# A two-layer decoder on eight cores: the norm ahead of the quantised product by blocks, its row and column terms beside it, and matmuls of ones between small ones

## The chip, the cores and the metric

The kernel runs on all 8 cores of one Trainium2 chip. Each core computes 64 rows of the output of one launch and exchanges nothing with the others. The metric is the device time in microseconds (us) of the slowest core.

## The reference

Two layers of a decoder, on x of 2 x 256 x 512 with a context of 2 x 512 x 512. Every block's input is a layer norm of the running x, and its output is added to x:

```python
# layer 0
a = causal_attention(ln(x), Wq, Wk, Wv)        # 32 heads of 16, 16 key/value heads, no output product
x = x + a
x = x + matmul(fake_quant(ln(x)), fake_quant(ctx))   # (round(v / s + z) clipped to 0..255, - z) * s
h = ln(x)
x = x + h + gelu(ternary_linear(rms_norm(h)))  # activations on 8 bits by row, weights -1, 0, 1
# layer 1
x = x + (causal_attention_alibi(ln(x)) @ Wo + bo)
x = x + cross_attention(ln(x), ctx)            # 32 heads of 128, 8 key/value heads, keys of ctx and of ln(x)
x = x + lora_linear(ln(x))                     # router over 15 routes, 8 experts of rank 16
```

A layer norm subtracts the mean of a row, so a constant added to a whole row of x does not change what the norm gives.

## The kernel before

A core holds all 256 rows of its batch in SBUF: X is [128, T=2, 512], rows on the partitions. Up to the cross-attention each core does the work for all 256 rows; there it takes its own 64.

There is no scheduler. Each engine has a program written by hand (the blocks `sync`, `gpsimd`, `tensor`, `scalar`, `vector` from L1155 on), and semaphores order them. Inside the two self-attentions a0 and a1, the order is one list, made by `self_order` (L72): four groups g of eight heads, in each four steps j with scores for the maxima (`max`), scores for the exponentials (`exp`), probabilities times values (`pv`), and transposes (`turn_k`, `turn_q`, `turn_m` of the maxima, `turn_o` of the output). `A0_EXTRAS` (L151) hangs other work onto steps (g, j) of a0: `split` n turns piece n of the context and key/value weights into a high bf16 half (ACT, L733) and a low one (POOL, L739); `quantise_ctx` and `quantise_w` quantise the context and the ternary weights; `colsum` sums the quantised context over its rows. The functions `self_pe`, `self_act`, `self_pool` and `self_dve` each walk the whole list and issue their engine's part, so an item's place in the list fixes its place in four queues.

After a0 comes the quantised product m0. DVE computes the norm's statistics (`ln_stats`, L1072: `bn_stats`, `bn_aggr`, plus epsilon), POOL raises them to -0.5 (`ln_pool`, L1085), DVE folds norm and scale into one affine form (qa, qb, L1741 to L1743) and quantises to XQ (L1745 to L1751; ACT does the first step of one half, L1578). PE transposes XQ (L1334), ACT and DVE copy it back, PE sums its rows (L1340) and multiplies (L1345). The zero points give a term for each row (`rowc`) and one for each column (`colb`); DVE adds both to the product, multiplies by the scales and adds X:

```python
scalar_tensor_tensor(out=TMP[:, t, :], in0=S[t], scalar=rowc[:, t:t + 1], in1=colb[:], op0=ALU.add, op1=ALU.add)
scalar_tensor_tensor(out=X[:, t, :], in0=TMP[:, t, :], scalar=qc[:, 2:3], in1=X[:, t, :], op0=ALU.mult, op1=ALU.add)
```

Then come the next norm and the ternary block f0. Around these, PE does projections of keys and values for the cross-attention, listed in `STRETCHES` (L176): two before the XQ transposes (stretch 0, lines L956 to L958 under "turn"), four and a transpose before those of f0 (stretch 1). Each projection is 12 matmuls of 512 columns in bf16 (high, low and mixed halves). f0's activations are transposed in L1356, its GELU is added in L1805, and its weights are put into XT (as WQN) by POOL in L1266, behind `ln_pool` 1. The weights of a1 are split in `weights_high` (ACT, L751) and `weights_low` (POOL, L757); set 0 of them right behind m0.

`warm_up` (L1305) issues matmuls of a [128, 128] bf16 tile of ones with itself, repeated to 512 columns, into a PSUM bank nobody reads. Before, it stands at the program's start and near its end.

## Time and profile before

| what | us |
|---|---|
| three runs: median (lowest to highest) | 327.75 (312.78 to 342.0) |
| the profiled execution | 314.12 |
| its longest span, core 1 | 312.3 |
| its shortest span, core 4 | 307.0 |
| TensorE matmuls busy on core 1 | 283.9 (91%) |
| VectorE busy | 182.5 (58%) |
| ScalarE busy | 164.6 (53%) |
| GpSimd busy | 97.8 (31%) |

The engines are called PE (TensorE; PEld are its weight loads), DVE (VectorE), ACT (ScalarE), POOL (GpSimd) and SP (SyncE, which issues the transfers here). Times in a view start at the core's first instruction. A row of a timeline has the start, the time, the engine, the line of the kernel, the instruction, what it writes and reads, the shapes, the count, and in brackets how long the engine was idle before it and what ended that. Tiles carry the name of the buffer that holds them: "room", "kv", "HIGH" and "LOW" in SBUF, "pair", "turn" and "acc" in PSUM. Busy PE includes modelled ends of pipelined matmuls: in a run of them, the distance of the starts counts. The granted clock is a share of 2.4 GHz.

### The profile page before, as it was taken

What the parts mean: (1) busy time and instruction counts of PE and PEld (TensorE: products, weight loads), DVE (VectorE), ACT (ScalarE), POOL (GpSimd) and SP (SyncE); (2) the same over time, 40 slices, a digit from 0 to 9 for tenths busy, and PEclk for the clock granted to TensorE, in tenths of its full rate; (3) what the DMA queues carried; (4) which work ended last, traced back from release to release, by engine and by line L of the source; (5) the groups of instructions that cost most, each with busy time, mean ns of one, the idle gap of its engine ahead of it and who ended that gap; (6) DMA issues with size and microseconds to landing.
All of it is one profiled execution on the core that took longest, in us unless ns stands there. A gap on an engine that the chain in (4) does not pass through costs nothing.

```text
span 312.3 us, 6089 instructions; the slowest of 8 cores (307.0 to 312.3 us)
## 1 busy us (share of the span) xinstructions
PE 283.9 (91%) x2374; PEld 157.1 (50%) x2374; DVE 182.5 (58%) x387; ACT 164.6 (53%) x331; POOL 97.8 (31%) x152
## 2 busy tenths in 40 slices
PE   6998699997779978779999999999989999999995
PEld 2534365454234544445555556554556676666542
DVE  3565856983869784667744027146556667666122
ACT  1144555547245862655556615547766766687311
POOL 3119390462855965430005113610500000000000
PEclk9788979999959999999999999988999999999999
DMA  6975899920000000000290008560023599222000
GB/s 173 223 276 167 286 314 340 217 73 3 0 2 0 0 0 1 2 2 2 100 293 16 2 0 222 195 256 2 1 79 115 212 316 307 88 69 121 1 2 17
DMA packets 7514, 35.09 MB, mean 112 GB/s; under 512 B 1342, under 2 KB 1726, under 8 KB 4798
## 3 DMA queue, kind: packets, MB, share of 16 engines
q1 hardware_dynamic: 7486, 34.71, 35.4%
q8 instruction: 19, 0.31, 0.4%
q14 instruction: 9, 0.07, 0.1%
HBM read 34.58 MB, written 0.13 MB: 111 GB/s over the span
## 4 chain that ended last, share of the span: by engine, by line
PE 69%; DVE 15%; ACT 4%; DMA 4%; issue 3%; POOL 2%; SPq 1%; DVEq 0%; ACTq 0%; POOLq 0%
PE acc L956 5%; PE acc L1469 5%; PE acc L957 5%; PE acc L958 5%; DVE nmax L898 4%; DMA qs<-in_m_scales 4%; PE turn L956 4%; PE turn L1402 4%; PE turn L958 3%; PE turn L957 3%; PE turn L623 3%; PE turn L1439 3%; PE pair L547 3%; PE acc L688 3%; PE pair L715 2%
## 5 line engine op out<-in xcount | busy, mean ns | idle before, releaser
L898 DVE TENSOR_REDUCE nmax<-pair 128x4 f32<-128x1024 f32 (+1 forms) x24 | 29.2, 1223 | 18.7 <-PE pair L547 18.6
L794 ACT ACTIVATE room<-pair 128x768 f32<-128x768 f32 x32 | 25.7, 812 | 26.9 <-PE pair L547 26.8
L739 POOL TENSOR_TENSOR LOW<-kv,HIGH 128x256 bf16<-128x256 f32 x40 | 26.3, 691 | 40.0 <-ACT HIGH L733 40.0
L1628 ACT ACTIVATE room<-pair,xnb,cq 128x768 f32<-128x768 f32 x16 | 16.0, 999 | 13.6 <-DVE xnb L1846 13.5
L1300 POOL TENSOR_TENSOR cq<-ssq,neghalf 128x2 f32<-128x2 f32 x8 | 5.6, 701 | 51.0 <-DVE ssq L1835 51.0
L757 POOL TENSOR_TENSOR room<-room 128x256 bf16<-128x256 f32 x24 | 16.1, 707 | 16.8 <-ACT room L751 16.8
L1063 POOL TENSOR_SCALAR ssk<-ssk 128x4 f32<-128x4 f32 x12 | 2.8, 232 | 52.3 <-ACT room L1024 51.8
L592 PE MATMUL turn<-kv,XT 128*128 128x512 f32 x32 | 17.6, 696 | 0.7 <-DVE room L862 0.7
L1844 DVE TENSOR_REDUCE xmx<-pair 128x1 f32<-128x768 f32 x16 | 15.2, 953 | 4.7 <-PE pair L958 4.7
L1642 ACT COPY room<-turn 128x1024 bf16<-128x1024 bf16 x16 | 16.2, 1016 | 2.7 <-PE turn L1439 2.5
L1856 DVE SCALAR_TENSOR_TENSOR room<-room,xri 128x768 bf16<-128x768 f32 x16 | 16.1, 1014 | 2.8 <-ACT room L1635 2.7
L623 PE MATMUL turn<-identb,room 128*128 128x128 bf16 x176 | 14.4, 234 | 2.5 <-DVE room L862 1.3
L1469 PE MATMUL acc<-room 128*64 128x512 f32 x64 | 15.5, 605 | 0.6 <-ACT room L1649 0.6
L623 PEld LDWEIGHTS turn<-identb,room 128*128 128x128 bf16 x176 | 11.8, 105 | 7.4 <-issue 3.7
L1635 ACT ACTIVATE room<-room,xri 128x768 bf16<-128x768 f32 x16 | 14.9, 947 | 0.0
L1439 PE MATMUL turn<-identb,room 128*128 128x128 bf16 x192 | 14.4, 219 | 0.2 <-DVE room L1863 0.2
L1024 ACT ACTIVATE room<-room 128x128 f32<-128x128 f32 x48 | 14.2, 298 | 0.2
L644 PE MATMUL pair<-room 64*128 64x128 bf16 x192 | 9.7, 220 | 4.7 <-ACT room L787 1.8
L890 DVE COPY room<-turn 128x512 f32<-128x512 f32 x14 | 9.6, 689 | 7.2 <-PE turn L623 7.0
L688 PE MATMUL acc<-room 128*32 128x256 f32 (+1 forms) x256 | 13.7, 332 | 0.1
L1439 PEld LDWEIGHTS turn<-identb,room 128*128 128x128 bf16 x192 | 12.0, 98 | 3.3 <-ACT room L1642 1.9
L956 PE MATMUL acc<-room,kv 128*128 128x256 bf16 x48 | 13.1, 273 | 0.0
(286 smaller groups left out, 710.2 us busy)
## 6 DMA issues: line engine op xcount, KB each, us to landing
room<-in_x_wq SPq DMA_DIRECT2D x8, 1024.0 KB, 6.7
room<-in_x_wo SPq DMA_DIRECT2D x8, 1024.0 KB, 7.2
kv<-in_wkv SPq DMA_DIRECT2D x8, 512.0 KB, 13.8
room<-in_a_w SPq DMA_DIRECT2D x4, 768.0 KB, 16.0
kv<-in_a_w SPq DMA_DIRECT2D x2, 512.0 KB, 7.9
kv<-in_a_w SPq DMA_DIRECT2D x1, 1024.0 KB, 14.5
kv<-in_ctx_t SPq DMA_DIRECT2D x2, 512.0 KB, 14.6
kv<-in_ctx_n SPq DMA_DIRECT2D x1, 1024.0 KB, 6.8
```

The source lines that it names most:

```text
L592: mm = nc.tensor.matmul(bank[:, 0:nw * P].rearrange("p (m f) -> p m f", m=nw), XT[:, c, t * P:(t + 1) * P], W0[:, st, c, :, :], start=(c = ...
L623: mm = nc.tensor.transpose(TBb[b][:, o:o + P], src[:, t, pr * 2 * EXT:(pr + 1) * 2 * EXT], identb[:])
L688: mm = nc.tensor.matmul(OB[g % 2][j * VW:(j + 1) * VW, cols + kt * P:cols + T * P], VX[:, st % 3, kt * HG + 4 * half + j, :], PE32[:, (4 * ...
L739: sub = nc.gpsimd.tensor_tensor(LOW[:, at_], STG[:, n % STAGES, o:o + STEP], HIGH[:, at_], ALU.subtract)
L794: nc.scalar.activation(PE32[:, q % RING], pair[f % 2][:].rearrange("p (h k) -> p h k", h=2)[:, :, 0:WID], ACT.Exp).then_inc(s.exps.sem, 1)
L898: nc.vector.tensor_reduce(dst, pair[f % 2][:].rearrange("p (e x k) -> p e x k", e=2, k=w), AX.X, ALU.max, negate=True).then_inc(s.max.sem, 1)
L956: nc.tensor.matmul(dst, high, mhigh, start=start, stop=False)
L957: nc.tensor.matmul(dst, high, mlow, start=False, stop=False)
L958: return nc.tensor.matmul(dst, low, mhigh, start=False, stop=stop)
L1439: mm = nc.tensor.transpose(TBb[b][:, o:o + P], src[:, h % 2, j, (2 * i + kk) * P:(2 * i + kk + 1) * P], identb[:])
L1469: mm = nc.tensor.matmul(OB[1][half * ROWS:(half + 1) * ROWS, :], OT[:, h % 2, o:o + ROWS], WOs[h % 3][:, 2 * half + j, :], start=(h == 0 a ...
L1642: nc.scalar.copy(PXT[:, (3 * h + i) % 6].rearrange("p k a n -> p (k a n)"), TBb[x_bank(("pt", h, i))]).then_inc(x_pta, 1)
```

## The change

Six edits:

1. `A0_EXTRAS`: the split of a1's weight set 0 (`split_w` 0) moves into a0 at (2, 0), and POOL's last step on f0's weights (`quantise_w` 2) to (3, 2).
2. `A0_PADS`, `A1_PADS` and calls of `warm_up`: 46 matmuls of ones at 17 places, 18 inside a0, 13 inside a1, 4 + 6 + 2 from a0's end to the product m0, and 3 ahead of stretch 3.
3. `block_stats`: the norm ahead of m0 takes its statistics by blocks of 128 columns as each group of heads is added to X. Block g - 1 is done behind group g; the last block, and the aggregation over all four, in `ln_stats` 1.
4. `colb` is multiplied by the scales in a0 and added to X beside PE's transposes of XQ. X then takes the scaled product in one operation.
5. The row term leaves this place: the norm that follows removes a row's constant. It is added to X with the GELU in f0.
6. The copy of one half of XQ's transposes stands ahead of the value residue of stretch 0 on DVE.

```diff
@@ A0_EXTRAS
-    (1, 3): [("quantise_ctx", 1), ("split", 6)], (2, 0): [("weight_abs",), ("quantise_ctx", 2)],
+    (1, 3): [("quantise_ctx", 1), ("split", 6)], (2, 0): [("weight_abs",), ("quantise_ctx", 2), ("split_w", 0)],
-    (3, 1): [("quantise_w", 1)], (3, 3): [("split", 8), ("split", 9)],
+    (3, 1): [("quantise_w", 1)], (3, 2): [("quantise_w", 2)], (3, 3): [("split", 8), ("split", 9)],
+A0_PADS = {
+    ("turn_m", 0): 2, ("exp", 0, 0): 1, ("max", 1, 1): 2, ("max", 1, 2): 2, ("exp", 0, 2): 2,
+    ("exp", 3, 3): 1, ("pv", 3, 1): 2, ("turn_o", 3): 6,
+}
+A1_PADS = {("turn_q", 0): 2, ("max", 0, 0): 4, ("part", ("project", 2, 0), 0): 3, ("turn_q", 1): 1, ("max", 1, 0): 3}
@@ self_pe
+                if item in s.pads:
+                    warm_up(s.pads[item], spare)
@@ self_pool
+                elif item == ("quantise_w", 2):
+                    pool.wait_ge(w_q, 2)
+                    pool.wait_ge(*s.proj(G // na * T))
...
@@ self_dve, turn_o and colsum
+                        if g > 0:
+                            block_stats(dve, s, g - 1)
...
+                    dve.wait_ge(small_evac, s.smalls.index(item) + 1)
+                    steps.mark(nc.vector.tensor_scalar(colb[:], colb[:], qc[:, 2:3], None, ALU.mult))
@@ ln_stats
+        def block_stats(dve, s, g):
+            dve.wait_ge(*s.done(g + 1))
+            f0 = (g % s.na) * 2 * P + (g // s.na) * P
+            for t in range(T):
+                nc.vector.bn_stats(blst[:, t, g, :], X[:, t, f0:f0 + P]).then_inc(ln_stat, 1)
...
+            if n == 1:
+                block_stats(dve, a0, G - 1)
@@ tensor
             self_pe(pe, a0)
+            warm_up(4, OB[1])
...
             pe.wait_ge(*a0.done(G))
+            warm_up(6, S[0])
             pe.wait_ge(m0_q, T)
...
             mm.then_inc(m0_turned, 1)
+            warm_up(2, S[0])
...
             ln_pe(pe, 3)
+            warm_up(3, S[3])
@@ vector
-            dve.wait_ge(*a0.done(G))
             ln_stats(dve, 1)
...
+            steps.wait()
+            dve.wait_ge(m0_q, T)
+            for t in range(T):
+                steps.mark(nc.vector.tensor_tensor(X[:, t, :], X[:, t, :], colb[:], ALU.add))
...
-            kv_dve(dve, STRETCHES[0][:1])
             dve.wait_ge(m0_turned, 1)
             nc.vector.tensor_copy(xqt[:, 256:512], S[3][:, 0:256]).then_inc(m0_xqt_d, 1)
+            kv_dve(dve, STRETCHES[0][:1])
             dve.wait_ge(m0_rows, 1)
-            steps(nc.vector.tensor_scalar(rowc[:], S[2][:, 0:T], qc[:, 3:4], None, ALU.mult))
+            steps.mark(nc.vector.tensor_scalar(rowc[:], S[2][:, 0:T], qc[:, 3:4], qc[:, 2:3], ALU.mult, ALU.mult))
...
-                nc.vector.scalar_tensor_tensor(out=TMP[:, t, :], in0=S[t], scalar=rowc[:, t:t + 1], in1=colb[:],
-                                               op0=ALU.add, op1=ALU.add).then_inc(m0_y, 1)
-                dve.wait_ge(m0_y, 2 * t + 1)
-                nc.vector.scalar_tensor_tensor(out=X[:, t, :], in0=TMP[:, t, :], scalar=qc[:, 2:3], in1=X[:, t, :],
+                nc.vector.scalar_tensor_tensor(out=X[:, t, :], in0=S[t], scalar=qc[:, 2:3], in1=X[:, t, :],
...
-                nc.vector.tensor_tensor(X[:, t, :], X[:, t, :], GEL[:, t, :], ALU.add).then_inc(f0_x, 1)
+                nc.vector.scalar_tensor_tensor(out=X[:, t, :], in0=X[:, t, :], scalar=rowc[:, t:t + 1], in1=GEL[:, t, :],
+                                               op0=ALU.add, op1=ALU.add).then_inc(f0_x, 1)
```

The lines of the changed kernel have other numbers: L984 to L986 are L956 to L958 there, L1339 is `warm_up`, L1367 the XQ transposes, L1379 the product, L753 and L771 POOL's subtractions, L861 its step on f0's weights, L1126 its power, L1793 DVE's copy of L1757.

PE between stretch 0 and stretch 1, before:

```order
L956 MATMUL turn<-HIGH 128x512
L957 MATMUL turn<-LOW,HIGH 128x512
L958 MATMUL turn<-HIGH,LOW 128x512
L1334 MATMUL pair<-identb,room 128x128 x8
L1340 MATMUL pair<-onesb,room 128x1 x8
L1345 MATMUL pair<-room 128x512 x8
L956 MATMUL acc<-HIGH 128x512
```

and now:

```order
L984 MATMUL turn<-HIGH 128x512
L985 MATMUL turn<-LOW,HIGH 128x512
L986 MATMUL turn<-HIGH,LOW 128x512
L1339 MATMUL pair<-onesb 128x512 x6
L1367 MATMUL pair<-identb,room 128x128 x8
L1339 MATMUL pair<-onesb 128x512 x2
L1374 MATMUL pair<-onesb,room 128x1 x8
L1379 MATMUL pair<-room 128x512 x8
L984 MATMUL acc<-HIGH 128x512
```

Six matmuls of ones stand ahead of the transposes and two behind them.

POOL from the middle of a0 to f0, before:

```order
L837 TENSOR_SCALAR kv<-kv,qsr,qs 128x512 x4
L739 TENSOR_TENSOR LOW<-kv,HIGH 128x256 x8
L844 TENSOR_SCALAR kv<-kv,wsc 128x512 x4
L739 TENSOR_TENSOR LOW<-kv,HIGH 128x256 x8
L1087 TENSOR_TENSOR lnrs<-lnve,neghalf 128x2
L1266 TENSOR_SCALAR XT<-kv 128x512 x4
L757 TENSOR_TENSOR room<-room 128x256 x6
L1087 TENSOR_TENSOR lnrs<-lnve,neghalf 128x2
L1272 TENSOR_TENSOR rrs<-msq,neghalf 128x2
```

and now:

```order
L852 TENSOR_SCALAR kv<-kv,qsr,qs 128x512 x4
L753 TENSOR_TENSOR LOW<-kv,HIGH 128x256 x4
L771 TENSOR_TENSOR room<-room 128x256 x6
L753 TENSOR_TENSOR LOW<-kv,HIGH 128x256 x4
L868 TENSOR_SCALAR kv<-kv,wsc 128x512 x4
L861 TENSOR_SCALAR XT<-kv 128x512 x4
L753 TENSOR_TENSOR LOW<-kv,HIGH 128x256 x8
L1126 TENSOR_TENSOR lnrs<-lnve,neghalf 128x2 x2
L1303 TENSOR_TENSOR rrs<-msq,neghalf 128x2
```

The six subtractions on a1's weights ("room") and the four steps on f0's ("XT") have left the stretch behind the power `lnrs`; they stand ahead of the last eight subtractions of pieces.

DVE from XQ to the next norm, before:

```order
L1751 TENSOR_SCALAR room<-room 128x512
L1754 TENSOR_SCALAR wqk<-wn 128x1
L979 TENSOR_TENSOR kv<-turn,kv 128x512
L1757 COPY room<-pair 128x256
L1759 TENSOR_SCALAR rowc<-pair,qc 128x2
L1763 SCALAR_TENSOR_TENSOR room<-pair,rowc,colb 128x512
L1766 SCALAR_TENSOR_TENSOR X<-room,qc,X 128x512
L1763 SCALAR_TENSOR_TENSOR room<-pair,rowc,colb 128x512
L1766 SCALAR_TENSOR_TENSOR X<-room,qc,X 128x512
```

and now:

```order
L1784 TENSOR_SCALAR room<-room 128x512
L1789 TENSOR_TENSOR X<-X,colb 128x512 x2
L1791 TENSOR_SCALAR wqk<-wn 128x1
L1793 COPY room<-pair 128x256
L1007 TENSOR_TENSOR kv<-turn,kv 128x512
L1796 TENSOR_SCALAR rowc<-pair,qc 128x2
L1800 SCALAR_TENSOR_TENSOR X<-pair,qc,X 128x512 x2
L1113 BN_STATS lnst<-X 128x6 x2
```

Two additions of `colb` stand ahead of the copy from "pair", the value residue ("kv") behind it, and of four operations on the product two are left.

## Rows read from the trace of the kernel before

**Rows 1.** Spans and granted clock of the cores, two of eight.

```profile
core 0: 311.4 us, clock 0.954
core 1: 312.3 us, clock 0.960
```

**Rows 2.** The page: granted clock by slices, chain by engine.

```profile
PEclk9788979999959999999999999988999999999999
...
PE 69%; DVE 15%; ACT 4%; DMA 4%; issue 3%; POOL 2%; SPq 1%; DVEq 0%; ACTq 0%; POOLq 0%
```

**Rows 3.** Windows of core 1: us, busy time by engine, clock.

```profile
core 1: us, PE busy (x) PEld busy (x) DVE busy (x) ACT busy (x) POOL busy (x), PEclk, DMA share, GB/s
...
87.00:94.00 7.00, 6.32 (x29) 2.52 (x27) 4.68 (x8) 3.44 (x4) 4.48 (x6) 0.52 0.01 2
```

**Rows 4.** Chain that ended last, core 1, 81 to 95 us: start, us, what.

```profile
81.58 0.72 POOL lnrs L1087
...
88.49 3.44 PE pair L1345 x8
...
94.33 0.22 PE acc L956
```

**Rows 5.** Timeline of core 1, 76 to 92 us: start, us, instruction, idle before.

```profile
76.24 5.24 POOL L739 TENSOR_TENSOR LOW<-kv,HIGH 128x256 bf16<-128x256 f32 x8 [6.77 <-ACT HIGH L733]
...
77.73 0.63 PE L699 MATMUL turn<-ident,room 128*128 128x128 f32 x4 [1.60 <-ACT room L801]
...
81.27 0.24 DVE L1081 TENSOR_SCALAR lnve<-lnmv 128x2 f32<-128x2 f32 x1
...
82.27 2.37 POOL L1266 TENSOR_SCALAR XT<-kv 128x512 bf16<-128x512 f32 x4
82.33 0.59 DVE L1741 TENSOR_SCALAR qa<-lnrs,qsr 128x2 f32<-128x2 f32 x1 [0.82 <-POOL lnrs L1087]
...
84.12 0.80 DVE L1745 TENSOR_SCALAR room<-X,qa,qb 128x512 f32<-128x512 f32 x1
...
86.78 0.66 PE L1334 MATMUL pair<-identb,room 128*128 128x128 bf16 x8 [2.18 <-DVE room L1751]
...
91.97 0.75 DVE L1763 SCALAR_TENSOR_TENSOR room<-pair,rowc,colb 128x512 f32<-128x512 f32 x1
```

**Rows 6.** Timeline of core 1, 98 to 104 us.

```profile
98.81 0.17 DVE L1780 TENSOR_TENSOR amx<-mab,rrs 128x2 f32<-128x2 f32 x1
...
99.61 0.49 DVE L1786 TENSOR_SCALAR room<-XN,ascl 128x512 f32<-128x512 f32 x1
...
103.66 0.61 PE L1356 MATMUL pair<-identb,room 128*128 128x128 bf16 x8
```

**Rows 7.** Timeline of core 0, 87 to 102 us.

```profile
87.48 1.89 PE L1345 MATMUL pair<-room 128*128 128x512 bf16 x8
...
92.14 1.27 DVE L1076 BATCH_NORM_STATS2 lnst<-X 128x6 f32<-128x512 f32 x2
...
101.12 0.62 PE L1356 MATMUL pair<-identb,room 128*128 128x128 bf16 x8 [0.82 <-DVE room L1791]
```

**Rows 8.** PE of core 1 in the first attention, 33 to 43 us.

```profile
33.01 0.64 PE L623 MATMUL turn<-identb,room 128*128 128x128 bf16 x8
...
37.60 0.40 PE L644 MATMUL pair<-room 64*128 64x128 bf16 x8 [0.82 <-DVE nmax L898]
...
40.39 2.72 PE L623 MATMUL turn<-identb,room 128*128 128x128 bf16 x24
```

**Rows 9.** PE of core 1 in the second attention.

```profile
125.52 0.40 PE L644 MATMUL pair<-room 64*128 64x128 bf16 x8 [1.19 <-ACT room L787]
```

**Rows 10.** Windows of core 0, columns as in rows 3.

```profile
123.00:127.00 4.00, 4.00 (x36) 1.75 (x33) 2.72 (x3) 2.16 (x3) 3.25 (x6) 0.57 0.00 0
...
203.00:218.00 15.00, 15.00 (x70) 7.80 (x69) 8.52 (x15) 9.14 (x23) 0.96 (x3) 0.81 0.26 87
```

**Rows 11.** The add of L1805 on core 1: ns min/median/max.

```profile
L1805 DVE TENSOR_TENSOR X<-X,room x2: 678/1089/1500, 108.2 to 109.6; 128x512 f32<-128x512 f32 x2
```

More of the change, by code:

```diff
@@ L441, in decoder_program, with __init__ @@
         class SelfAttention:
-            def __init__(self, n, na, extras, before=None):
-                self.na, self.order = na, self_order(na, extras)
+            def __init__(self, n, na, extras, pads, before=None):
+                self.na, self.order, self.pads = na, self_order(na, extras), pads
                 self.w_in = [sem(f"{n}_w_in{i}") for i in range(G // na)]
@@ L576, in fill_free @@
                         pe.wait_ge(*s.exps(4 * g + r + 1))
+            spare = OB[1] if s is a0 else S[3]
             for item in s.order:
                 kind = item[0]
+                if s is a1 and item == ("max", 0, 1):
+                    spare = OB[1]
+                    pe.wait_ge(*kv_emptied(kv_last(3, 4)))
+                if item in s.pads:
+                    warm_up(s.pads[item], spare)
                 if kind == "part":
@@ L701, in self_pe @@
                     mm.then_inc(s.o_turned.sem, 1)
+                    spare = OB[g % 2]
                 elif kind == "turn_att":
@@ L825, in self_pool @@
         def self_pool(pool, s):
+            na = s.na
             for item in s.order:
@@ L839, in self_pool @@
                     quantised.then_inc(ctx_q, 1)
+                elif item == ("quantise_w", 2):
+                    pool.wait_ge(w_q, 2)
+                    pool.wait_ge(*s.proj(G // na * T))
+                    quantised = WQN[:].rearrange("p c d -> p (c d)")
+                    for o in range(0, C * D, 2 * STEP):
+                        shifted = nc.gpsimd.tensor_scalar(quantised[:, o:o + 2 * STEP], FW[:, o:o + 2 * STEP], 1.0, -ROUND,
+                                                          ALU.mult, ALU.add)
+                    shifted.then_inc(w_q, 1)
                 elif item == ("quantise_w", 0):
@@ L1260, in _ @@
             ln_pool(pool, 1)
-            pool.wait_ge(w_q, 2)
-            pool.wait_ge(*a0.proj(G // a0.na * T))
-            quantised = WQN[:].rearrange("p c d -> p (c d)")
-            for o in range(0, C * D, 2 * STEP):
-                shifted = nc.gpsimd.tensor_scalar(quantised[:, o:o + 2 * STEP], FW[:, o:o + 2 * STEP], 1.0, -ROUND, ALU.mult,
-                                                  ALU.add)
-            shifted.then_inc(w_q, 1)
-            weights_low(pool, 0)
             ln_pool(pool, 2)
```

27 lines of the change are left out of this document (15 added, 12 removed).

## The prediction

> **What bounds the kernel now.** I read four views, in this order.
>
> First the cores. They run alone and the slowest one is the time: core 1 with 312.3 us, core 0 with 311.4 [rows 1]. The profiled execution took 314.12 us, 1.8 more than its longest span, and my sum is made against it. The three plain runs have a median of 327.75, but they spread from 312.78 to 342.0; the profiled execution lies by the lowest of them, and so does my forecast.
>
> Then the page. TensorE holds 69% of the chain that ended last, so its clock is time, and the clock by slices (of 7.8 us) has holes at the sixth and the twelfth [rows 2]. In the windows, core 1 has a granted clock of 0.52 from 87 to 94 us [rows 3], the 1.2 GHz level, right after a stretch in which PE sat idle 2.18 us ahead of the transposes of L1334 [rows 5].
>
> Then the chain between the two attentions. POOL's splits of pieces 8 and 9 (eight L739) run from 76.24 to 81.48 [rows 5]. Behind them in POOL's queue stands the power that the norm needs, L1087 at 81.58; after it come DVE's affine steps, the product L1345 (3.44 us for eight matmuls, 0.43 each), and projections that take 0.22 each once the clock is back [rows 4]. DVE had the variance at 81.51 (81.27 + 0.24) [rows 5]: the norm's statistics and POOL's splits end within 0.03 us of each other.
>
> Last, core 0, which had its full clock in this product: eight matmuls in 1.89 us, and yet its transposes L1356 came 13.64 us after L1345, having waited 0.82 us for DVE [rows 7]. Core 1 needed 103.66 - 88.49 = 15.17 [rows 4, 6]. So with a full clock the DVE chain of the second norm is the next bound, and the change shortens that one too.
>
> **The change part by part (core 1).**
>
> *Norm by blocks.* Two `bn_stats` over 512 columns leave the tail of the attention, four over 128 columns stand there (blocks 2 and 3). DVE gains a few tenths at most, and POOL's splits still end at 81.48 and release L1087. Worth 0. It would count only with the splits earlier, and they stay where they were. The six small ones inside the attention lie on DVE beside PE's work: 0.
>
> *POOL's list.* `quantise_w` 2 (four L1266, 2.37 us from 82.27) moves ahead of the splits, into the 6.77 us in which POOL idles before them [rows 5]. Now the three steps on 128x2 behind L1087 no longer run beside it. L1741 took 0.59 us there; its like L1780 took 0.17 without POOL, 0.20 with the wait [rows 5, 6]. From L1741 to L1745 it is 84.12 - 82.33 = 1.79, and will be 0.6: -1.2. L1745 took 0.80, its like L1786 0.49 [rows 5, 6]: -0.3. So XQ is ready 1.5 earlier.
> The Trainium skill (SBUF — State Buffer, "SBUF: two separate sides") states that DVE and GpSimd take a shared port pair in turn for a whole instruction. The rows above agree. By that rule the weight splits, moved to (2,0), would hold up DVE there in the same way, which is the next term.
>
> *Weight splits (1, 0) into (2,0).* One ACT cast and six POOL subtractions of about 0.65 (5.24 over 8 [rows 5]) now run while DVE bounds the attention. One or two DVE steps wait up to one such subtraction: 0 to +1.3, I take +0.4, the loss that L1741 shows. The extra multiplication of `colb` costs DVE 0.5 to 0.8 but PE has other work queued: 0, with +0.5 as its upper end.
>
> *Matmuls of ones.* 46 new ones, 0.22 each at full clock [rows 4], 10 us in all. Those put where PE already waits cost nothing: two or four each ahead of waits such as 0.82 (three such places) [rows 8], 1.60 with six [rows 5], 1.19 with four (five such places in the second attention, one of them at its start) [rows 9]. The rest of the free ones stand in gaps of the same kind. Those without a wait in front are paid. Two ahead of `turn_m` 0 (33.01, PE busy up to there [rows 8]) and one ahead of `exp` (0,0): +0.5. One ahead of `exp` (3,3): +0.2. One ahead of `turn_q` 1: +0.2. Six stand between the first key/value stretch and L1334: the stretch ends at 84.6 - the idle time of 2.18 ahead of 86.78 [rows 5] - and six take 1.3, so the transposes can't start before 85.9, where XQ would allow 85.3. That takes 0.6 of the 1.5 back: -0.9 remains. The bounds for the paid ones: 0 if all fit, and +3 if they run at 1.2 GHz.
>
> *What the clock gives.* In the first attention, 24 transposes take 2.72 us at half clock where eight take 0.64 at nearly full [rows 8]. The full rate would give 1.3 back, but `turn_m` 1 then waits for DVE's copy of its bank: -1.0 (0 to -1.5). For the product and the second projections, PE needs 8 and 48 matmuls of 0.22 and four transposes, 1.7 + 10.4 + 0.4 = 12.5 us from L1345 to L1356, where it took 15.17: -2.7, if DVE keeps up.
>
> *The terms beside the product.* DVE did two steps a row block, 0.75 for the first, about as much for the second [rows 5]. Now it does one. The first statistics start 2.5 us behind L1345 (1.73 for both products, 0.04 to start, one step of 0.75), where core 0 shows 4.66 [rows 7]. So DVE would allow L1356 at 13.64 - 2.16 = 11.5, under PE's 12.5: PE stays the bound. The addition of `colb` to X takes two steps between XQ and the copy of L1757, beside PE's transposes: 0, or +0.2 if the copy is late. The add of L1805 becomes an operation with two inputs and a scalar; its two took 0.68 and 1.50 [rows 11], the new one should lie at 0.75 to 1.1: 0, between -0.5 and +0.5.
>
> *Sum, core 1.* First attention +0.4 + 0.5 + 0.2 - 1.0 = +0.1; affine -0.9; L1345 to L1356 -2.7; second attention +0.2; together -3.3, span 309.0. Core 0 gets less from the product (13.64 to 12.5, -1.1) but had a clock of 0.57 from 123 to 127 us [rows 10], where the ones should give it 4 x 0.43 = 1.7 back: 0.1 - 0.9 - 1.1 - 1.7 + 0.2 = -3.4, 308.0. Core 1 stays slowest: 309.0 + 1.8 = **310.8 us**, 1.1% under 314.12. Two per cent, 6.3 us, is about what a measurement of this kernel can tell from no change.
>
> **The rivals.**
>
> *The clock doesn't follow.* The ones wait in idle gaps, and the clock falls all the same, some us later. For it: PE was 6.32 of 7 us busy from 87 to 94 [rows 3] at 0.52, so being busy does not bring it back at once. Against it: by 94.33 it was back [rows 4], after no more than steady work. Then the -1.0 and -2.7 are lost and the rest stays: +1.1 - 0.9 + 0.2 = +0.4, 314.5 us.
>
> *Everything fits.* No pad is paid, the affine gain counts with its 1.5, the first attention gives 1.5, and the stretch from 203 to 218 us at 0.81, which core 0 shows [rows 10], does not come on any core (2.4 us by the price below). -1.5 - 1.5 - 2.7 - 2.4 = -8.1: 306.0 us. Against it: the two pads at 33.01 have no gap in front of them.
>
> *The 0.81 level spreads (the slower side).* Beside the two levels the rows show 0.81 for 15 us [rows 10]. If the denser TensorE work made it last, each us at 0.81 would cost 1/0.81 - 1 = 0.235 of PE's share of the chain, 0.69 [rows 2]: 0.16 us. To turn -3.3 into more than +6.3 it takes 9.6 / 0.16 = 60 us more of it; from the first pads (33 us) to the first projections of the second attention is 85 us. With 85 us: -3.3 + 13.6 = +10.3, 324.4 us. Against it: 46 matmuls are 10 us in a span of 312.
> The Trainium skill (TensorE: Matmul & The Clock Gate, "Part 1: The HAM clock gate") says that a current limit takes a whole die to 13/16 of the clock once three of its cores run dense matmuls, and that operands of all ones don't trip it. The 0.81 agrees with the level; the second half would speak for harmless pads, which no row here shows.
>
> **How the numbers follow.** Forecast 0.62 (own range 308.5 to 313), clock doesn't follow 0.16, everything fits 0.15, slower side 0.07. Faster by over 2% (under 307.8) comes from "everything fits" and a little of the forecast's edge: 0.16. Slower by over 2% (over 320.4) is the last: 0.07. Within 2% is the rest, 0.77. The range reaches from 305.5, past "everything fits", to 316.0, past "clock doesn't follow" with its unpaid bounds (+1.3 for DVE beside POOL).
>
> **What the next profile would show.** Right: on core 1, no window at 1.2 GHz from 38 to 43 and from 79 to 94 us; L1345's successor with eight matmuls in about 1.9 us; 12.5 us from there to the f0 transposes, without a wait of PE for DVE; the three 128x2 steps at about 0.2 each; L1087's successor still released by POOL's own splits at about 81.5; core 0 at full clock from 123 to 138. Wrong: half clock left in these places, PE idle ahead of the product's transposes, DVE steps of 0.6 at 60 to 65 us that PE waits for, or POOL's splits starting later than 76.4.

## The result and the profile after

The changed kernel took 309.08 us (median of 7 runs, 308.76 to 310.69), the kernel before 311.94 us beside it (median of 4 runs, 310.34 to 312.78): a ratio of 0.990, 95% interval 0.988 to 0.993. That is 1% faster, within the 2% called no change. Forecast: 310.8, range 305.5 to 316.0, "within 2%" at 0.77. In some executions, of this and of other kernels below, one die's cores ran at a lower clock; those times are left out, and stages are read from the other cores.

The profiled execution took 309.93 us. Its spans and clocks, three cores of eight:

```profile
core 0: 308.1 us, clock 0.991
core 1: 304.8 us, clock 0.994
...
core 5: 307.7 us, clock 0.997
```

The page (of core 0, the slowest now; [rows 2] are of core 1), clock by slices and the chain by engine:

```profile
PEclk9979999999999999999999999999999999999998
...
PE 55%; DVE 19%; issue 11%; ACT 7%; DMA 4%; POOL 2%; SPq 1%; POOLq 0%; DVEq 0%; ACTq 0%
```

The holes at the sixth and twelfth slices are gone. The 7 in the third is a half-clock stretch near 20 us, which cores 0 and 7 alone show. The windows of core 1 against [rows 3], columns as there:

```profile
16.00:33.00 17.00, 15.59 (x116) 7.30 (x114) 11.42 (x17) 7.99 (x11) 10.08 (x16) 1.00 0.56 188
...
87.00:94.00 7.00, 7.00 (x34) 3.23 (x33) 6.46 (x20) 3.73 (x18) 2.97 (x5) 1.00 0.00 0
203.00:218.00 15.00, 13.76 (x75) 7.22 (x73) 9.48 (x18) 11.44 (x32) 4.59 (x6) 1.00 0.01 2
```

and of core 0, which had 0.57 there before [rows 10]:

```profile
123.00:127.00 4.00, 4.00 (x44) 2.01 (x43) 3.59 (x4) 2.31 (x3) 3.10 (x5) 1.00 0.00 0
```

The timeline of core 1, 73 to 98 us, answers to [rows 5, 6]:

```profile
73.56 5.25 POOL L753 TENSOR_TENSOR LOW<-kv,HIGH 128x256 bf16<-128x256 f32 x8 [1.83 <-ACT HIGH L747]
...
78.14 0.70 DVE L1120 TENSOR_SCALAR lnve<-lnmv 128x2 f32<-128x2 f32 x1
...
78.91 0.71 POOL L1126 TENSOR_TENSOR lnrs<-lnve,neghalf 128x2 f32<-128x2 f32 x1
...
79.65 0.23 DVE L1774 TENSOR_SCALAR qa<-lnrs,qsr 128x2 f32<-128x2 f32 x1 [0.82 <-POOL lnrs L1126]
...
80.38 0.55 DVE L1778 TENSOR_SCALAR room<-X,qa,qb 128x512 f32<-128x512 f32 x1
...
81.75 1.46 PE L1339 MATMUL pair<-onesb 128*128 128x512 bf16 x6
...
83.05 0.61 PE L1367 MATMUL pair<-identb,room 128*128 128x128 bf16 x8
...
84.08 0.41 DVE L1793 COPY room<-pair 128x256 f32<-128x256 f32 x1
...
84.64 0.34 PE L1374 MATMUL pair<-onesb,room 128*128 128x1 bf16 x8 [0.55 <-DVE room L1793]
84.84 1.89 PE L1379 MATMUL pair<-room 128*128 128x512 bf16 x8
...
97.36 0.61 PE L1390 MATMUL pair<-identb,room 128*128 128x128 bf16 x8
```

Eight matmuls of the product now take 1.89 us where they took 3.44 [rows 4], and the transposes of the second projection follow without a wait for DVE, 97.36 - 84.84 = 12.52 us behind the product's start. The splits and the variance step still end together (78.81 and 78.84), and the power step is behind both.

A span is hard to read, since the first projections begin anywhere from 15 to 19 us. So I cut each core's span at instructions that all kernels have. The table gives the us from each mark to the next, from the starts in the timelines:

| from ... to | before, core 0 | before, core 1 | after, core 0 | after, core 1 |
|---|---|---|---|---|
| start ... first projection's addition (DVE) | 16.37 | 18.02 | 18.64 | 15.93 |
| ... first product with values (PE) | 25.86 | 25.02 | 24.20 | 23.63 |
| ... sum of absolute weights, `wab` (DVE) | 15.90 | 15.90 | 15.90 | 15.90 |
| ... `qa` (DVE, L1741, now L1774) | 23.39 | 23.39 | 24.20 | 24.19 |
| ... XQ's transposes (L1334, now L1367) | 4.46 | 4.45 | 3.39 | 3.40 |
| ... product (L1345, now L1379) | 1.50 | 1.57 | 1.80 | 1.79 |
| ... second transposes (L1356, now L1390) | 13.64 | 15.31 | 12.52 | 12.52 |
| ... X's addition (L1805, now L1839) | 4.54 | 4.53 | 4.52 | 4.53 |
| ... X's addition behind the second attention | 79.32 | 77.63 | 77.80 | 77.77 |
| ... end | 126.4 | 126.5 | 125.2 | 125.2 |

(The 15.17 of the prediction counted from the chain's row; the timeline has L1345 0.14 earlier.) From the first projection on, core 1 is 5.4 us shorter and core 0 5.5. Core 0, now the slowest, gained only 3.3 in its span (311.4, now 308.1), because its start was 2.3 later this time.

Over all eight cores, the stretch from the first projection's addition to X's addition behind the second attention took 167.6 us on average before and takes 163.5 now.

### The profile page after: what moved, and what is told of

It reads as the page before. It is cut to its first block, busy times and chain, and to the rows that moved or that the text cites. A ratio compares the mean times of both kernels' runs of the same rounds, so it can differ in the third digit from the quotient of the medians.

```text
span 308.1 us, 6164 instructions; the slowest of 8 cores (303.9 to 308.1 us)
## 1 busy us (share of the span) xinstructions
PE 283.6 (92%) x2397; PEld 157.1 (51%) x2420; DVE 181.0 (59%) x394; ACT 164.0 (53%) x331; POOL 98.5 (32%) x152
## 4 chain that ended last, share of the span: by engine, by line
PE 55%; DVE 19%; issue 11%; ACT 7%; DMA 4%; POOL 2%; SPq 1%; POOLq 0%; DVEq 0%; ACTq 0%
DMA qs<-in_m_scales 4%; DVE nmax L922 3%; PE acc L985 3%; PE acc L986 3%; PE acc L984 3%; PE turn L1437 3%; PE turn L985 3%; PE turn L984 3%; PE pair L554 3%; PE turn L636 3%; PE acc L701 3%; PE turn L986 3%; PE pair L729 2%; PE turn L605 2%; PE acc L1504 2%
## 5 line engine op out<-in xcount | busy, mean ns | idle before, releaser
L753 POOL TENSOR_TENSOR LOW<-kv,HIGH 128x256 bf16<-128x256 f32 x40 | 26.4, 697 | 31.4 <-ACT HIGH L747 31.4
L771 POOL TENSOR_TENSOR room<-room 128x256 bf16<-128x256 f32 x24 | 16.2, 709 | 12.0 <-ACT room L765 12.0
L1879 DVE TENSOR_REDUCE xmx<-pair 128x1 f32<-128x768 f32 x16 | 15.2, 952 | 3.3 <-PE pair L986 3.3
L636 PE MATMUL turn<-identb,room 128*128 128x128 bf16 x176 | 13.1, 219 | 2.5 <-DVE room L899 1.0
L1339 PE MATMUL acc<-onesb 128*128 128x512 bf16 x44 | 14.2, 445 | 1.0 <-POOL onesb L1273 1.0
L1474 PE MATMUL turn<-identb,room 128*128 128x128 bf16 x192 | 14.4, 219 | 0.2 <-DVE room L1898 0.2
L1052 ACT ACTIVATE room<-room 128x128 f32<-128x128 f32 x48 | 14.2, 298 | 0.2
L636 PEld LDWEIGHTS turn<-identb,room 128*128 128x128 bf16 x176 | 10.6, 97 | 6.9 <-issue 2.8
L1474 PEld LDWEIGHTS turn<-identb,room 128*128 128x128 bf16 x192 | 12.0, 98 | 3.3 <-ACT room L1676 1.9
L785 ACT CAST room<-room 128x512 bf16<-128x512 f32 x6 | 3.7, 617 | 18.8 <-DVE room L886 18.8
## 6 DMA issues: line engine op xcount, KB each, us to landing
kv<-in_a_w SPq DMA_DIRECT2D x1, 1024.0 KB, 14.2
```

Source lines behind the costliest of these rows:

```text
L636: mm = nc.tensor.transpose(TBb[b][:, o:o + P], src[:, t, pr * 2 * EXT:(pr + 1) * 2 * EXT], identb[:])
L753: sub = nc.gpsimd.tensor_tensor(LOW[:, at_], STG[:, n % STAGES, o:o + STEP], HIGH[:, at_], ALU.subtract)
L771: sub = nc.gpsimd.tensor_tensor(W1P[n][:, 1, o:o + STEP], w[:, o:o + STEP], W1P[n][:, 0, o:o + STEP], ALU.subtract)
L1474: mm = nc.tensor.transpose(TBb[b][:, o:o + P], src[:, h % 2, j, (2 * i + kk) * P:(2 * i + kk + 1) * P], identb[:])
```

## The experiments

Two theories stood against each other. **A**: the matmuls of ones keep TensorE at 2.4 GHz, and that is most of the gain. **B**: the reordering on DVE and POOL is. Theory A names four places; I took the ones away at all of them, at two of them, and put them alone into the kernel before.

**e1_no_ones**: the kernel after without its 46 ones.

```diff
-A0_PADS = {("turn_m", 0): 2, ...}
+A0_PADS = {}
-A1_PADS = {("turn_q", 0): 2, ...}
+A1_PADS = {}
-            warm_up(4, OB[1])
-            warm_up(6, S[0])
-            warm_up(2, S[0])
-            warm_up(3, S[3])
```

> The changed kernel without its 46 matmuls of ones. Theory A (the ones hold the clock, and that is most of the gain): 1.2 GHz is back on most cores around 38 to 43 us and from 85 to 94 us; from the product to the f0 transposes 15.2 us in place of 12.5 where it is; the steps from DVE's qa to the XQ transposes 3.0 in place of 3.4; in all about 312, 3 us over the changed kernel. Theory B (the reordered DVE and POOL work is the gain, the ones only cost): 12.5 us from product to f0 transposes stays, and the time is 308 or less.

Measured: 312.40 us (8 runs), ratio 1.003 (0.9995 to 1.007). The whole gain is gone. Two windows of core 5, and the product there:

```profile
36.00:42.00 6.00, 5.40 (x59) 3.76 (x58) 3.22 (x5) 2.66 (x4) 6.00 (x10) 0.50 0.77 242
...
87.00:94.00 7.00, 7.00 (x27) 2.86 (x26) 5.15 (x14) 1.57 (x8) 0.71 (x2) 0.78 0.01 2
```

```profile
84.06 0.61 PE L1362 MATMUL pair<-identb,room 128*128 128x128 bf16 x8 [0.87 <-DVE room L1777]
85.92 0.34 PE L1368 MATMUL pair<-onesb,room 128*128 128x1 bf16 x8 [1.25 <-DVE room L1786]
86.12 3.11 PE L1373 MATMUL pair<-room 128*128 128x512 bf16 x8
```

PE waited 0.87 and then 1.25 us, and behind that the product ran at 1.2 GHz, 3.11 us for 1.89. On six cores the stage took 14.0 to 14.2; I had expected 15.2, but the clock was back in under 4 us. On the two others (1 and 4) the clock had fallen in the value projections ahead of the transposes: there these came 1.1 later (4.24 for 3.14) and the product was at full speed again (12.52). Either way 1.1 to 1.7 us. Cores 2 and 4 lost 2.2 more in the second attention (79.95).

The first attention shows the same. Every core of e1, and of the kernel before, is at 1.2 GHz for some us between 32 and 45 us, and again between 77 and 94 us; of the kernel after and of e2 below, no core is. Core 1 before and after:

```profile
36.00:42.00 6.00, 4.37 (x64) 3.12 (x62) 5.03 (x8) 5.30 (x8) 3.78 (x6) 0.79 0.84 270
```

```profile
36.00:42.00 6.00, 5.38 (x87) 3.30 (x86) 4.06 (x6) 4.11 (x6) 6.00 (x10) 1.00 0.79 220
```

**e2_only_ones**: the kernel before with the same 46 ones at the same places, nothing else.

```diff
+A0_PADS = {("turn_m", 0): 2, ...}
+A1_PADS = {("turn_q", 0): 2, ...}
...
+                if item in s.pads:
+                    warm_up(s.pads[item], spare)
```

> The kernel before with the 46 matmuls of ones at the same places and nothing else of the change. Theory A: no 1.2 GHz from 38 to 43 and 79 to 94 us; the stretch up to the first probabilities-times-values product as short as in the changed kernel; from the product to the f0 transposes 13.6 us (DVE is late next, as core 0 showed before), so about 310.0, 2.5 to 3 under before. Theory B: 313 or more.

Measured: 308.79 us (3 runs), ratio 0.988 (0.982 to 0.995), as much as the whole change. The average from the first projection to X's addition behind the second attention is 163.6 here and 163.5 in the kernel after; e1 has 166.2. The timeline of core 1:

```profile
84.97 0.62 PE L1349 MATMUL pair<-identb,room 128*128 128x128 bf16 x8 [0.81 <-DVE room L1768]
...
86.48 1.89 PE L1361 MATMUL pair<-room 128*128 128x512 bf16 x8
...
100.14 0.62 PE L1372 MATMUL pair<-identb,room 128*128 128x128 bf16 x8 [0.83 <-DVE room L1808]
```

The clock is full, and now the DVE chain ends the stage, 13.66 us with a wait of 0.83, which is what core 0 had shown [rows 7]. The rest of the change is the difference from here to the kernel after, by stages behind `wab`: +0.58 up to `qa`, -0.98 to the transposes, +0.28 to the product, -1.13 in the product's stage, +0.64 up to the second attention's end: -0.61 together, which the times, on which 0.6 is 0.2%, can't show. So parts of it that were right are paid back by others. The following runs look for those.

**e3_no_ones_m0** and **e4_no_ones_a1**: the kernel after without the ones around the quantised product (`exp` (3,3), `pv` (3,1), `turn_o` 3, and the four, six and two), and without those of the second attention (`A1_PADS` and the three).

```diff
-    ("exp", 3, 3): 1, ("pv", 3, 1): 2, ("turn_o", 3): 6,
-            warm_up(4, OB[1])
-            warm_up(6, S[0])
-            warm_up(2, S[0])
```

```diff
+A1_PADS = {}
-            warm_up(3, S[3])
```

> The changed kernel without the ones at the end of the first attention and around the quantised product (1 + 2 + 6 and 4 + 6 + 2); those up to 40 us and those of the second attention stay. Theory A: 1.2 GHz in the product and the projections behind it on most cores, 15.2 us there instead of 12.5, less 0.2 for the one ahead of exp (3,3) and 0.4 ahead of the XQ transposes: about 311.2. Theory B: 308.5.

> The changed kernel without the 16 ones of the second attention and ahead of stretch 3. Theory A with my sum: 0.2 us less from the f0 addition to that of the second attention on cores whose clock holds (77.6 in place of 77.8), but 1.5 to 2 more on a core whose clock falls there, as core 0's did before; the slowest core decides: 308.9 to 310.5. Theory B: 308.5.

Measured: 310.60 us (ratio 0.994, 0.990 to 0.997) and 310.92 (0.996, 0.993 to 0.999), each between none and all. Without the first group the half clock was in the value projections, so that the transposes came late (3.9 to 4.2, five cores), or in the product (14.1 to 14.8, three cores). Core 1, at 1.2 GHz from the second of these rows on:

```profile
73.85 0.63 PE L711 MATMUL turn<-ident,room 128*128 128x128 f32 x4 [1.60 <-ACT room L814]
75.38 0.58 PE L983 MATMUL turn<-HIGH 128*128 128x512 bf16 x1 [0.90 <-DVE osc L940]
```

The stretch up to `qa` fell by 0.23. This is the price of the one ahead of `exp` (3,3): from the transposes ahead of it to the scores behind it are 0.77 us with it and 0.56 without. The transposes came 0.26 earlier where the clock held, since the six were not ahead of them. But the product came no earlier for that: it waits for DVE's copy, 2.05 behind the transposes where it was 1.79, so that `qa` to the product is 5.19 either way. At this place the six cost nothing. Without the second group three of eight cores lost 1.0 us (78.8), the others gained 0.07 (77.72 for 77.79): that is all that those ones cost.

**e5_w0_later**: the weights' split away from (2,0). **e6_wq_back**: the last quantising step of the weights behind the norm again.

```diff
-    (2, 0): [("weight_abs",), ("quantise_ctx", 2), ("split_w", 0)],
+    (2, 0): [("weight_abs",), ("quantise_ctx", 2)],
             ln_pool(pool, 1)
+            pool.wait_ge(m0_turned, 1)
+            weights_low(pool, 0)
             ln_pool(pool, 2)
```

```diff
-    (3, 2): [("quantise_w", 2)],
             ln_pool(pool, 1)
+            pool.wait_ge(w_q, 2)
+            for o in range(0, C * D, 2 * STEP):
+                shifted = nc.gpsimd.tensor_scalar(...)
```

> The kernel after, but the split of the second attention's first weights stands behind the norm again (as before the change), with GpSimd held until the quantised rows are turned, so that it runs beside the product. It undoes the step that the prediction gave no cost beyond +0.4. Theory 'collision': of the +0.81 between the quantised context's reduction (wab) and the norm's affine step (qa), 0.30 comes from DVE's third step of the context (L956, 1.51 against 1.22) standing beside GpSimd's L771. Then L956 is back at 1.22 and wab to qa falls from 24.20 to 23.9; qa to the turned rows and the product's start stay (3.39, 1.79), the product's stage stays at 12.5 as GpSimd is then beside a DVE that waits. Theory 'queue': the +0.81 is all the longer DVE queue (column sums and block statistics), and the step beside the reduction is not on the path: wab to qa stays at 24.2 within 0.1. In both the whole moves by less than 0.5 us.

> The kernel after, but GpSimd's subtraction of the rounding constant (quantise_w 2, four 128x512) stands behind the norm's power step again. Theory 'GpSimd's list': the affine and rounding steps of XQ were slow in the kernel before because GpSimd's operations ran beside them, so qa to the turned rows rises from 3.39 by about 1.0 to 4.4 for as long as this list (about 2.9 us) lies beside them: the 128x2 steps L1774 to L1776 at 0.4 to 0.6 each where they take 0.16 to 0.23, the affine step L1778 over 0.55. Theory 'clock': the 1.06 that was gained there comes from TensorE's clock and the ones; then it stays at 3.4. The time as a whole: 309.5 to 310.5 by the first, 309.1 by the second. The start of the attention's tail may come 0.1 to 0.3 earlier.

Measured, e5: 23.92 up to `qa` on every core, -0.28, and nothing elsewhere (308.3 us, one run). The step L956 beside POOL's subtractions in the kernel after, and without them in e5 (ns):

```profile
L956 DVE TENSOR_SCALAR room<-kv x1: 1511/1511/1511, 57.7 to 57.7; 128x2048 bf16<-128x2048 f32 x1
```

```profile
L956 DVE TENSOR_SCALAR room<-kv x1: 1216/1216/1216, 56.8 to 56.8; 128x2048 bf16<-128x2048 f32 x1
```

Measured, e6: the transposes at 4.37 behind `qa` in place of 3.39, and a further 0.35 to the product: with XQ later, the transposes wait for it and no longer for the six ones, and the column additions ahead of DVE's copy are waited for in full; 310.0 us (one run). The steps of core 4 are as they were in [rows 5], beside the list of 2.37 us on POOL:

```profile
80.21 0.59 DVE L1771 TENSOR_SCALAR qa<-lnrs,qsr 128x2 f32<-128x2 f32 x1 [0.82 <-POOL lnrs L1117]
...
82.00 0.80 DVE L1775 TENSOR_SCALAR room<-X,qa,qb 128x512 f32<-128x512 f32 x1
```

"Collision" and "GpSimd's list" hold, within 0.02 us of the sizes expected.

**e7_full_stats**: the norm's statistics over whole rows.

```diff
-                        if g > 0:
-                            block_stats(dve, s, g - 1)
...
+            dve.wait_ge(*a0.done(G))
             ln_stats(dve, 1)
```

> The kernel after, but the statistics of the first quantised norm are read over whole rows (two 128x512) behind the last addition, as before the change, in place of 128x128 blocks during the attention. The prediction gave this part no worth, since GpSimd's splits end with DVE's statistics. Theory 'tie': wab to qa changes by -0.2 to +0.2: the three block steps that leave the attention (0.47 each beside queued work) give back what the whole-row statistics (1.3 to 1.5 against 0.86 for the last block's four) cost. Theory 'it carries': the block statistics are what shortens the tail, and without them wab to qa grows by 0.5 or more.

Measured: 308.9 us (one run), and 23.91 up to `qa`, 0.29 less. So the block statistics cost 0.29, outside either theory's range. Core 4 of the kernel after, and of e7:

```profile
65.55 0.47 DVE L1104 BATCH_NORM_STATS2 ssk<-X 128x6 f32<-128x128 f32 x2
65.94 0.67 DVE L914 COPY room<-turn 128x512 f32<-128x512 f32 x1
...
67.28 1.51 ACT L808 ACTIVATE room<-pair 128x768 f32<-128x768 f32 x2 [1.00 <-PE pair L554]
```

```profile
68.33 1.51 ACT L808 ACTIVATE room<-pair 128x768 f32<-128x768 f32 x2 [0.71 <-PE pair L554]
```

The pair of 128-column statistics stands ahead of the copy of the last group's maxima, and ScalarE's first exponent of the group waits 1.00 us where it waits 0.71 without them. In the tail the tie is as forecast: X's last addition to the power step takes 2.45 with blocks and 2.46 without.

**e8_splits_early**: the splits out of the tail.

```diff
-    (3, 1): [("quantise_w", 1)], (3, 2): [("quantise_w", 2)], (3, 3): [("split", 8), ("split", 9)],
+    (3, 0): [("split", 8)], (3, 1): [("quantise_w", 1)], (3, 2): [("quantise_w", 2), ("split", 9)],
-            warm_up(6, S[0])
+            warm_up(3, S[0])
```

> The kernel after, but the last two weight pieces are split at (3, 0) and (3, 2) in place of (3, 3), and three ones instead of six stand ahead of the turned rows. In the kernel after, GpSimd's 5.25 us of splits end at 77.88, with DVE's variance step (0.70 beside it), and GpSimd's power step follows at 77.99; ScalarE's two casts of 1.0 each stand ahead of the last gather. Theory 'GpSimd and the shared port set the tail': X's addition falls from 0.56 to 0.42, the variance step from 0.70 to about 0.2, the gather comes up to 0.3 earlier, so wab to qa falls from 24.20 by 0.6 to 1.0; qa to the turned rows then waits for TensorE (value projections end at about 80.8, and three ones take 0.65) and grows by up to 0.5, and the sum to the turned rows falls by 0.5 to 0.8: 308.5. Theory 'the attention's chain sets it': GpSimd's splits among the last exponents delay them by ScalarE's casts (1.0 each), wab to qa stays or grows by up to 1.0, 309 to 310.

Measured: 24.53 up to `qa`, +0.34, -0.08 to the transposes, +0.09 to the product: slower by 0.35 by its stages, though its time was 308.41 (4 runs; ratio 0.985, 0.981 to 0.990, to a kernel before that took 313.31 beside it). A few runs don't tell half a microsecond apart here; the stages do. ScalarE of core 4:

```profile
70.78 0.81 ACT L808 ACTIVATE room<-pair 128x768 f32<-128x768 f32 x1 [1.00 <-PE pair L554]
71.48 1.04 ACT L747 CAST HIGH<-kv 128x1024 bf16<-128x1024 f32 x1
72.42 0.81 ACT L808 ACTIVATE room<-pair 128x768 f32<-128x768 f32 x1
```

The tail did shrink (L1120 from 0.70 to 0.17, and 0.56 in all from X's addition to the power step), but the casts delayed the exponents by 0.9. The second theory holds, for casts without a gap.

**e9_w0_stats_copy** has the edits of e5 and e7 and the one shown first; **e10_one_split_hold** has the second diff and three ones ahead of the transposes.

```diff
+            nc.vector.tensor_copy(xqt[:, 256:512], S[3][:, 0:256]).then_inc(m0_xqt_d, 1)
+            steps.wait()
             for t in range(T):
                 steps.mark(nc.vector.tensor_tensor(X[:, t, :], X[:, t, :], colb[:], ALU.add))
...
-            nc.vector.tensor_copy(xqt[:, 256:512], S[3][:, 0:256]).then_inc(m0_xqt_d, 1)
```

```diff
-    (2, 3): [("quantise_w", 0)],
+    (2, 3): [("quantise_w", 0), ("split", 8)],
-    (3, 3): [("split", 8), ("split", 9)],
+    (3, 3): [("split", 9)],
-    [("turn_k", 1), ("proj_k", 3), ("turn_k", 2), ("proj_v", 7)],
+    [("turn_k", 1), ("proj_k", 3), ("proj_v", 7), ("turn_k", 2)],
                     pool.wait_ge(kv_r, n + 1)
+                    if held:
+                        pool.wait_ge(*held)
```

> The kernel after, with three edits whose places lie apart in the trace. First the weights' split behind the norm (as in e5_w0_later) and whole-row statistics (as in e7_full_stats) together, each of which took wab to qa from 24.20 to 23.9. Theory 'one queue': both shorten the same queue, that of VectorE ahead of the copy of the third group's maxima (turn_m 3), which the first exponent of that group waits for; together they give 0.3 to 0.4: 23.8 to 23.9. Theory 'two costs': the split costs at the context's step and the statistics at the tail, together 0.55 to 0.6: 23.6. Second, VectorE copies the turned rows before it adds the column term to X, so that the product doesn't wait behind these additions: xt to prod from 1.79 back to 1.5 (1.50 with the ones alone), and the product's stage stays at 12.5, since the additions (1.29) are done before the first 512-column product ends; a rival has the stage grow by what the products' outputs wait for VectorE: 12.5 to 12.8. The whole: 308.2 to 308.6.

> The kernel after, with two edits far apart. First, one of the last two weight pieces is split at (2, 3), into ScalarE's gap of 1.00 ahead of the exponent (3, 0), and the other stays at (3, 3); three ones stand ahead of the turned rows instead of six. In e8_splits_early the casts behind (3, 0) cost the exponents more than the tail gave back. Theory 'the cast finds the gap': the attention up to the last gather stays or comes 0.3 earlier, GpSimd ends its splits before X's last addition, the variance step falls from 0.70 to 0.17: wab to qa 23.4 to 23.8; the turned rows then wait for TensorE, qa to xt 3.4 to 3.9. Theory 'every cast is on the path': 24.5 or more. Second, GpSimd holds the key normalisation of unit 2 until X's addition behind Gelu is done, and TensorE turns that key behind the value projection. Theory 'shared port': the addition (2.20 for two) falls to about 1.3, and add to add2 from 77.79 to 77.15, unless the turned key comes late; rival: the normalisation then lies beside the norm's statistics and takes 0.3 to 0.6 of it back: 77.4 to 77.8.

Measured, e9: 23.61 up to `qa` ("two costs": -0.28 and -0.29 add up), 1.50 to the product as expected, and the product's stage unmoved at 12.52. One thing I had not expected: the stretch to the second attention's end fell from 77.79 to 77.26. Here DVE's chain in the product's stage was later, POOL's work behind it too, and the normalisation that had begun 0.2 us behind X's additions began 0.75 behind them. POOL in the kernel after (core 1, the additions start at 101.89), and in e9 (core 0, they start at 102.19):

```profile
102.05 1.49 POOL L1096 TENSOR_TENSOR room<-room,rk 128x512 f32<-128x512 f32 x1
```

```profile
102.93 1.58 POOL L1094 TENSOR_TENSOR room<-room,rk 128x512 f32<-128x512 f32 x1
```

That was an accident of this order, and e10 makes it on purpose: 77.01. The additions in the kernel after (ns min/median/max), and in e10:

```profile
L1839 DVE SCALAR_TENSOR_TENSOR X<-X,rowc,room x2: 751/1140/1529, 101.9 to 102.6; 128x512 f32<-128x512 f32 x2
```

```profile
L1841 DVE SCALAR_TENSOR_TENSOR X<-X,rowc,room x2: 746/749/752, 101.6 to 102.2; 128x512 f32<-128x512 f32 x2
```

"Shared port" holds; what the rival would have taken back did not appear. The other half of e10 held as well: with its cast in ScalarE's gap, the one early split gives 23.64 up to `qa`, -0.56, and 3.27 to the transposes. The product then starts 0.13 later behind them (1.92), as DVE's copy still stands behind the column additions. One run each: 307.2 and 306.3 us.

**e11_all** joins these parts; **e12_affine_first** is e11_all with one more edit, made after its trace.

```diff
+                        if g == 2:
+                            for done in range(3):
+                                block_stats(dve, s, done)
-            warm_up(4, OB[1])
+            warm_up(3, OB[1])
-            warm_up(6, S[0])
```

```diff
-            kv_act(act, STRETCHES[0][:1])
             act.wait_ge(m0_affine, 1)
             nc.scalar.activation(TMP[:, 1, :], X[:, 1, :], ACT.Identity, ...)
-            kv_act(act, STRETCHES[0][1:])
+            kv_act(act, STRETCHES[0])
```

> A version put together from what the runs showed. The kernel after, with: the second attention's first weights split behind the norm (-0.30 in e5_w0_later); the statistics of blocks 0 to 2 all behind X's addition of block 2, where VectorE is idle for about 3 us, so that one block is left for the tail (e7_full_stats showed that block statistics inside the attention cost 0.29; two statistics of about 0.2 less in the tail); one split at (2, 3) and one at (3, 3); no ones ahead of the turned rows and three instead of four ahead of the value projections; VectorE's copy ahead of the column additions (-0.28); the key normalisation of unit 2 held behind X's addition (-0.79 in e10_one_split_hold). Theory 'parts add up': wab to qa 22.6 to 22.9 (24.20), qa to the turned rows 2.9 to 3.2 (3.39), xt to prod 1.50, prod to tr 12.52, add to add2 77.0; together 3 us less than the kernel after: 306.0 (305.5 to 306.8). Theory 'TensorE takes over': the value projections (24 matmuls of 0.216 behind the last turned sums) hold the turned rows at wab + 26.5, and the gain is 2.0 to 2.4: 306.7 to 307.1. Theory 'the ones are missed': without the six ones TensorE's clock falls to half in the product's stage, which takes 14 or more on some cores, and the time is 308 or more.

> The version e11_all with one edit: ScalarE does the affine step of the second row tile (L1616, 0.82) ahead of the first value projection's cast (L1004, 0.59), which stood ahead of it and held it from 79.06, when its factors were ready, to 79.45; VectorE waited 0.27 for it. Theory 'cast ahead': qa to the turned rows falls from 3.38 to 3.1, the rest stays (wab to qa 22.87, xt to prod 1.50, prod to tr 12.52, add to add2 77.00), 0.25 less than e11_all; the time 305.5 to 306.5 where no core is held at a lower clock. Theory 'TensorE': the value projections end at the same time as the rows, and only 0.05 to 0.1 is won, 3.3.

Measured, e11: 306.49 us (3 runs, 305.66 to 307.49). Its stages are 22.86 up to `qa`, 3.38, 1.50, 12.52, 4.53, 77.00: 2.4 us less than the kernel after. The size is that of "TensorE takes over", the cause was another: with the value projections done in time, DVE waited for ScalarE, whose affine step stood behind a cast.

```profile
80.38 0.43 DVE L1785 TENSOR_SCALAR room<-room 128x512 bf16<-128x512 f32 x1 [0.27 <-ACT room L1616]
```

In e12 that wait is gone: 3.14 to the transposes on all eight cores, the rest as in e11. "Cast ahead" holds. And though no ones stood ahead of the transposes, the clock held. TensorE has no gap over 0.3 us there: the value projections reach up to the transposes (the last starts at 80.28), and the wait behind these is 0.24.

```profile
80.70 0.61 PE L1370 MATMUL pair<-identb,room 128*128 128x128 bf16 x8
...
81.98 0.35 PE L1377 MATMUL pair<-onesb,room 128*128 128x1 bf16 x8 [0.24 <-ACT room L1619]
```

The time is 307.11 us (5 runs, 304.56 to 307.40), the ratio 0.979, 0.973 to 0.985: 2.1% under the kernel before, with an interval that reaches to both sides of 2%. Its stages are the shortest of all, 2.7 us under those of the kernel after (0.25 of it by e12's own edit).

## Why the prediction was right, and where it was not

The forecast of 310.8 was 1.7 us above the 309.08 measured, inside its own range. It was made from the 314.12 of one execution; the runs beside the result had 311.94, and 3.3 less than that is 308.6. Point by point:

- **Clock in the product's stage, -2.7.** 15.31 to 12.52 on core 1, -2.79; the forecast of 12.5 holds on all eight cores, and 13.64 to 12.52 on core 0 as well. e2 shows that both halves were needed: the ones alone end at DVE's 13.65, and e1 that a shorter DVE chain alone ends at 14.0 to 14.2 or pays ahead of it.
- **POOL's list, XQ 1.5 earlier.** L1774 is at 0.23 and L1778 at 0.55 for 0.59 and 0.80 [rows 5], and e6 gives 0.98 back when the list returns. The size was 1.3: in e1, where TensorE waits for XQ, the step is 3.13 for 4.46.
- **The six ones ahead of the transposes, 0.6.** Mis-sized: they hold the transposes for 0.26 (e1, e3), and the product not at all, since this waits for DVE's copy. From `qa` to the product core 1 gained 0.83, with the column additions below in it, where the forecast had 0.9.
- **First attention's clock and pads, -0.5 together.** Mis-sized. On cores 1, 2 and 4 of e1, whose only half-clock stretch before the first product is the one near 37 us, the stretch took 23.4 to 23.6; on cores 2, 4 and 6 of the kernel after, at full clock up to there, it is 22.4 to 22.6: -0.7 to -1.2.
- **Weights' split into (2,0), +0.4.** 0.28 (e5), at L956, which DVE's share of the stage had to bear.
- **Norm by blocks, 0.** This step failed. The tail is worth 0, as said, but "the six small ones lie beside PE's work" is wrong for one pair, which holds up the copy for the last group's first exponent: +0.29 (e7). With the split's 0.28 and the 0.23 of the one ahead of `exp` (3,3) this makes the +0.8 up to `qa`, against the 0.6 forecast.
- **Column additions beside PE's transposes, 0 or +0.2.** It was over the upper end: +0.29 (1.79 for 1.50 in e9), PE waiting 0.55 for DVE's copy.
- **The add of L1805, 0.** Mis-sized, for a collision that the sum left out. The form costs 0.06 a piece: 0.75 in e10 for the 0.69 of cores that nothing disturbed before. But [rows 11] are of a core on which the second piece stood beside POOL's key normalisation, and 1500 is its price. In the kernel before cores 1, 2, 3 and 5 had this; on core 4, as on 0, 6 and 7, the two pieces were

```profile
L1805 DVE TENSOR_TENSOR X<-X,room x2: 683/688/693, 104.8 to 105.4; 128x512 f32<-128x512 f32 x2
```

With the change it came to all eight cores. Against e2, which has it on none, the stage is 0.64 longer; core 1, which had it already, lost 0.15.
- **Second attention, clock on core 0 -1.7, pads +0.2.** 79.32 to 77.80, -1.5. The half clock had cost core 0 more, 2.2 (79.32 against the 77.09 of cores 4, 6 and 7); the pads cost 0.07 (e4), and the collision above took the rest back.
- **Not in the sum: the stretches at 0.81.** Core 1 had them before, and not after, which is worth 1.3 us in the last stage alone (126.5 to 125.2) and part of the first attention's 1.4. Core 1 of the kernel before, windows with the columns of [rows 3]:

```profile
16.00:33.00 17.00, 15.32 (x81) 6.56 (x80) 10.49 (x27) 7.67 (x10) 10.12 (x16) 0.84 0.67 235
...
203.00:218.00 15.00, 15.00 (x70) 7.82 (x69) 9.03 (x20) 8.63 (x20) 1.34 (x2) 0.81 0.33 134
```

The rival "everything fits" had that price. The ones did not do it: e1 has none and shows 1.00 from 203 to 218 on all eight cores. What brings this level was not tried.
- **The slowest core.** I had core 1 at 309.0 and core 0 at 308.0. Core 1 came out at 304.8, as its start was 2.1 earlier and its 0.81 was gone; core 0 at 308.1, but with a start 2.3 later and stages 5.5 shorter, where 3.4 was forecast. So the number for core 0 is near by two errors that cancel.

The rival "the clock doesn't follow" fell by e2. "Everything fits" was nearer than its 0.15 said: from the first projection on, cores 0 and 1 are 5.4 to 5.5 shorter, between the forecast's 3.3 and its 8.1, and core 0's late start hid 2.3 of it. But of its terms only the missing 0.81 came as stated; one pad was paid and XQ gave less than 1.5. The slower rival asked for more 0.81 and there was less.

The Trainium skill (TensorE: Matmul & The Clock Gate, "Part 1: The HAM clock gate") says that operands of all ones don't trip the limit at 13/16. The runs agree as far as they go: the nine profiles with 39 to 46 of these ones (after, e2, e5 to e10, e12) have a clock of 1.00 from 203 to 218 us. Since e1 has it too, they tell only that the ones did no harm. The prediction also took from this section of the Trainium skill that a whole die goes to this level. The trace differs: in the kernel before, cores 0 and 1 were at 0.81 from 203 to 218 us, while of the same die core 3 had 1.00, as core 2 here:

```profile
203.00:218.00 15.00, 14.95 (x83) 8.15 (x83) 10.70 (x19) 11.57 (x34) 2.36 (x4) 1.00 0.25 91
```
